# Grouping and order of the first two batches in a state-space and mixture-of-experts kernel

**Trace summary.** One profiled execution on the slowest core, in us unless ns is written; L12 is line 12 of the kernel. 1 busy time (PEld: TensorE's weight loads), 2 busy tenths in 40 slices (PEclk: granted clock), 3 DMA queues, 4 the chain that ended last, 5 costly groups with the idle time before them and its releaser, 6 DMA issues.

```text
span 614.8 us, 16562 instructions
## 1 busy us (share of the span) xinstructions
PE 576.0 (94%) x4661; PEld 496.8 (81%) x4662; DVE 421.0 (68%) x799; ACT 432.3 (70%) x780; POOL 425.0 (69%) x621
## 2 busy tenths in 40 slices
PE   2989888988789999999999999999999999999995
PEld 1666666677678998898898988989899898998984
DVE  5878997799988998865374655655546555564654
ACT  4888779948789968876667576675766757667570
POOL 2897796801165516888787887787787877778874
PEclk9979988998999999999999999999999999999998
DMA  8995887655320315312222222122111212111120
GB/s 311 411 365 180 284 283 233 224 188 177 138 61 21 121 35 181 130 60 66 62 85 77 76 66 63 50 75 68 55 61 52 77 38 71 61 55 35 52 65 13
DMA packets 33588, 72.63 MB, mean 118 GB/s; under 512 B 6520, under 2 KB 19089, under 8 KB 33553
## 3 DMA queue, kind: packets, MB, share of 16 engines
q1 hardware_dynamic: 21488, 46.67, 21.3%
q0 software_dynamic: 11232, 25.20, 13.3%
q10 hardware_dynamic: 832, 0.31, 0.2%
HBM read 50.64 MB, written 27.00 MB: 126 GB/s over the span
## 4 chain that ended last, share of the span: by engine, by line
PE 73%; DVE 11%; issue 6%; POOL 5%; ACT 2%; DMA 1%; DVEq 0%; SPq 0%; POOLq 0%; ACTq 0%
PE ps_bu L937 10%; PE ps_bu L938 10%; PE ps_bu L939 10%; PE ps_t L908 5%; PE ps_y L908 5%; PE ps_y L910 5%; PE ps_y L909 5%; PE ps_t L910 5%; PE ps_t L909 5%; PE ps_bu L760 3%; PE ps_y L776 2%; POOL out L509 2%; PE ps_t L742 2%; DVE area L1049 1%; PE ps_bu L819 1%
## 5 line engine op out<-in xcount | busy, mean ns | idle before, releaser
L1392 DVE SCALAR_TENSOR_TENSOR ring<-ring,h_scale 128x512 f16<-128x512 f32 x156 | 114.0, 750 | 84.6 <-ACT ring L702 80.5
L937 PE MATMUL ps_bu<-area,ring 128*128 x616 | 167.9, 273 | 0.3 <-issue 0.3
L938 PE MATMUL ps_bu<-area,ring 128*128 x616 | 167.9, 273 | 0.0
L939 PE MATMUL ps_bu<-area,ring 128*128 x616 | 167.9, 273 | 0.0
L702 ACT ACTIVATE ring<-ring,bwt 128x512 f16<-128x512 f32 x144 | 103.9, 722 | 27.5 <-ACT ring L694 27.5
L519 POOL DMA_INDIRECT work<-base_rows,idx_b x74 | 91.4, 1235 | 17.1 <-issue 15.1
L694 ACT ACTIVATE ring<-ps_t,b1t,inv_in 128x256 f32<-128x256 f32 x156 | 78.5, 555 | 33.9 <-PE ps_t L910 29.7
L471 POOL DMA_INDIRECT work<-xn_rows,idx_x x70 | 80.9, 1155 | 25.1 <-issue 24.5
L509 POOL DMA_INDIRECT out<-ring,idx_b x74 | 82.4, 1114 | 17.4 <-issue 12.4
L908 PE MATMUL ps_t<-work,area 128*128 128x256 f16 x312 | 85.1, 273 | 1.8 <-ACT work L603 1.7
L909 PE MATMUL ps_t<-work,area 128*128 128x256 f16 x312 | 85.0, 273 | 0.0
(11 more groups left out here) (297 smaller groups left out, 1080.9 us busy)
## 6 DMA issues: line engine op xcount, KB each, us to landing
ring<-L_ffn_W SPq DMA_DIRECT2D x14, 1024.0 KB, 6.5
xn_rows<-area SPq DMA_DIRECT2D x8, 1024.0 KB, 9.4
base_rows<-area SPq DMA_DIRECT2D x8, 1024.0 KB, 6.4
area<-L_attn_u SPq DMA_DIRECT2D x7, 1024.0 KB, 19.2
work<-L_ffn_W SPq DMA_DIRECT2D x3, 1024.0 KB, 5.5
area<-L_ffn_W SPq DMA_DIRECT2D x3, 1024.0 KB, 5.2
work<-base_rows,idx_b POOLq DMA_INDIRECT x74
out<-ring,idx_b POOLq DMA_INDIRECT x74
```

What stands on the lines that cost most here:

```text
L937: t.matmul(dst, hh, wh, start=(c == 0), stop=False)
L938: t.matmul(dst, hh, wl, start=False, stop=False)
L939: last = t.matmul(dst, hl, wh, start=False, stop=(c == C - 1))
L1392: v.scalar_tensor_tensor(out=hlo[p][:, cs], in0=h32[:, cs], scalar=h_scale[:, bass.ds(e, 1)], in1=hhi[p][:, cs], op0=ALU.mult, op1=ALU.sub ...
```

**Starting point.**

| quantity | before |
|---|---|
| time, median of 3 runs (lowest to highest) | 615.57 us (615.38 to 622.9) |
| profiled execution: its time, its span | 616.82 us, 614.8 us |
| TensorE busy | 576.0 us (94%) |
| ScalarE busy | 432.3 us (70%) |
| GpSimd busy | 425.0 us (69%) |
| VectorE busy | 421.0 us (68%) |
| chain that ended last, by engine | PE 73%; DVE 11%; issue 6%; POOL 5%; ACT 2% |

**Computes.**

```python
x  = u                                             # (16, 512, 256)
xn = layernorm(x)                                  # over the features
Bu = einsum('bld,nd->bln', xn, B_w)                # 64 states
lam = sigmoid(log_lambda)
h  = causal_convolution(lam[n] ** t, Bu)           # same as h[t] = lam * h[t-1] + Bu[t]
y  = einsum('bln,dn->bld', h, C_w) + D * xn
aff = (xn @ waff.T) / (norm(xn) * norm(waff))      # 8 experts
mask[e] = (argmax(aff) == e) & (rank of the token in its batch for e < cap)
ffn = sum_e( gelu((xn * mask[e]) @ W1[e] + b1[e]) @ W2[e] + b2[e] )
out = x + y + ffn
```

**Modification.**

- The first two batches, which were one group for mean and variance, are a group each: `GROUPS` starts with (0, 1), (1, 2), (2, 4).
- ScalarE's Exp for the decay `lam` comes ahead of the first square root, instead of behind the first transposed batch; `deviation(1)` comes ahead of `turned(0)`, and `normal(1)` behind it.
- The four late small loads (`d_bc`, `st_b2`, `st_b1`, `thr_bc`) go to SyncE's queue, behind the third load of `u`; they were in ScalarE's queue behind the four early ones.
- TensorE transposes the small weights ahead of the first batch, and forms the first batch's states ahead of the transposes of the second batch.
- TensorE runs 10 products that nothing reads ahead of the small weights, and 12 behind them (`unused`).
- VectorE takes the moments of batches 2 and 3 after it has prepared the small weights and the decay.

```diff
--- before.py
+++ after.py
@@ -265,13 +265,13 @@
         SUMS = (1, 2, 3, 4, 6, 7, 8, 9, 10, 11, 12, 14)
         HIGHS = (3, 4, 5, 6, 7, 8, 9, 11, 12, 13, 14, 15)
 
-        GROUPS = [(0, 2), (2, 4)] + [(g, g + 4) for g in range(4, B, 4)]
+        GROUPS = [(0, 1), (1, 2), (2, 4)] + [(g, g + 4) for g in range(4, B, 4)]
 
         def group_of(b):
             return [i for i, (b0, b1) in enumerate(GROUPS) if b0 <= b < b1][0]
 
         def group_at(b):
-            return {max(b0 - 2, 0): i for i, (b0, _) in enumerate(GROUPS) if i > 0}.get(b)
+            return {max(b0 - 2, 0): i for i, (b0, _) in enumerate(GROUPS) if i > 1}.get(b)
 
         def xn_free(eng, i):
 
@@ -319,6 +319,10 @@
             for b in range(2):
                 sp.dma_start(xu_(b), u_v[:, b, :]).then_inc(s[f"x_in{b}"], 16)
             u_in(1)
+            sp.dma_start(d_bc[:, :], D_w.partition_broadcast(P)).then_inc(s["p_late"], 16)
+            sp.dma_start(st_b2, b2).then_inc(s["p_late"], 16)
+            sp.dma_start(st_b1, b1.rearrange("e (c p) -> (e c) p", p=P)).then_inc(s["p_late"], 16)
+            sp.dma_start(thr_bc[:, :], threshold.partition_broadcast(P)).then_inc(s["p_late"], 16)
             u_in(2)
             raw_in(0)
             u_in(3)
@@ -558,10 +562,6 @@
             act.dma_start(st_w, waff).then_inc(s["p_early"], 16)
             act.dma_start(st_c[:, :, 1:NB], C_w.rearrange("(k p) n -> p k n", p=P)).then_inc(s["p_early"], 16)
             act.dma_start(lam[1:NB, 0:1], log_lambda).then_inc(s["p_early"], 16)
-            act.dma_start(d_bc[:, :], D_w.partition_broadcast(P)).then_inc(s["p_late"], 16)
-            act.dma_start(st_b2, b2).then_inc(s["p_late"], 16)
-            act.dma_start(st_b1, b1.rearrange("e (c p) -> (e c) p", p=P)).then_inc(s["p_late"], 16)
-            act.dma_start(thr_bc[:, :], threshold.partition_broadcast(P)).then_inc(s["p_late"], 16)
 
             def deviation(i):
                 cols = slice(GROUPS[i][0] * Q, GROUPS[i][1] * Q)
@@ -602,13 +602,14 @@
                 act.wait_ge(s["wsum_ok"], EARLY + 2)
                 a.copy(g_bc[:, 2 * i * D:(2 * i + 2) * D], zero_out(i)).then_inc(s["g_out"], 1)
 
-            deviation(0)
-            normal(0)
-            normal(1)
-            turned(0)
             act.wait_ge(s["p_early"], 4 * 16)
             act.wait_ge(s["consts"], 1)
             a.activation(lam[0:NB, 1:2], lam[0:NB, 0:1], ACT.Exp, scale=-1.0).then_inc(s["lam_exp"], 1)
+            deviation(0)
+            normal(0)
+            deviation(1)
+            turned(0)
+            normal(1)
             for b in range(B):
 
                 if group_at(b) is not None:
@@ -743,7 +744,12 @@
                                            xn_(b)[:, q * D + k * P:q * D + (k + 1) * P], ident[:])
                     last.then_inc(s["xt_ok"], 1)
 
-            turn(0)
+            def unused(n):
+
+                for _ in range(n):
+                    t.matmul(ps_y[:, 0:P], ident[:], ident[:], start=True, stop=True)
+
+            unused(10)
             pe.wait_ge(s["p_early"], 4 * 16)
             for k in range(K):
                 t.transpose(ps_bu1[:, k * N:(k + 1) * N], st_b[:, k * P:(k + 1) * P], ident[0:N, 0:N])
@@ -752,6 +758,8 @@
             for k in range(K):
                 last = t.transpose(ps_bu1[:, 384 + k * E:384 + (k + 1) * E], st_w[:, k * P:(k + 1) * P], ident[0:E, 0:E])
             last.then_inc(s["pe_const"], 1)
+            unused(12)
+            turn(0)
 
             def states_in(b):
                 pe.wait_ge(s["xt_out"], K * (b + 1))
@@ -791,11 +799,14 @@
 
             pe.wait_ge(s["dve_const"], 1)
             for b in range(B):
-                if b + 1 < B:
-                    turn(b + 1)
-                states_in(b)
                 if b == 0:
+                    states_in(0)
+                    turn(1)
                     constants()
+                else:
+                    if b + 1 < B:
+                        turn(b + 1)
+                    states_in(b)
                 if b > 0:
                     routed(b - 1)
                     if b < B - 1:
@@ -1092,12 +1103,10 @@
             def be_(x):
                 return x.rearrange("p (a e) -> p a e", a=1).to_broadcast([P, T, E])
 
-            moments(0)
-            link(moments(1))
+            link(moments(0))
             variance(0)
             rstd_of(0)
-            moments(2)
-            link(moments(3))
+            link(moments(1))
             variance(1)
             dve.wait_ge(s["pe_const"], 1)
             dve.wait_ge(s["consts"], 1)
@@ -1109,6 +1118,10 @@
             link(v.tensor_scalar(lam[0:NB, 2:3], lam[0:NB, 1:2], 1.0, None, ALU.add))
             link(v.reciprocal(lam[0:NB, 3:4], lam[0:NB, 2:3]))
             link(v.memset(lam[0:1, 3:4], 0.0))
+            rstd_of(1)
+            moments(2)
+            link(moments(3))
+            variance(2)
 
             def setup():
                 dve.wait_ge(s["pe_const"], 2)
@@ -1177,7 +1190,7 @@
                 if b == 1:
                     w_norms()
                     link(moments(7))
-                    variance(2)
+                    variance(3)
                 if b == 8:
                     dve.wait_ge(s["bmax_in"], 16)
                     v.tensor_reduce(bmax[:, E:2 * E], b1_all.rearrange("a (p e) -> a e p", e=E), AX.X, ALU.max).then_inc(s["bmax_used"], 1)
```

**Outcome.** The edit cost 0.7% of the run time.

| quantity | before | after |
|---|---|---|
| median, 20 executions each | 616.01 us | 620.14 us |
| ratio to before, 95% interval | | 1.007, 1.0052 to 1.0088 |
| profiled execution: its time, its span | 616.82 us, 614.8 us | 620.14 us, 618.0 us |
| TensorE busy | 576.0 us | 583.4 us |
| VectorE busy | 421.0 us | 420.8 us |

The change makes the kernel 0.7% slower. Executions of one kernel scatter (those of the kernel before went from 613.52 to 622.9 us), so medians and intervals are compared.

A forecast was written before the change was run, and what follows sets the result against it. VectorE, nearly full after the start, was taken as the bound: the first scan about 6 us earlier, of which 3 us, two thirds of VectorE's 4.4 us idle time, reach the end, giving 612.6 us, range 609 to 616 us.

The forecast's parts named there:

- the first batch is normalised from 8.8 us: Start, ScalarE: with its own group the first batch is normalised from perhaps 8.8 us instead of 9.59 us.
- The step's other half: Start, VectorE: a group of its own spares the first batch the second one's moments, about 1.5 us, before the square root.
- The other side: Early small loads landing at 10 us or later delay ScalarE's Exp and all batches by about 3 us; about 617 us.
- TensorE's order: Start, TensorE: small weights are already transposed, and the second batch's transposes no longer stand ahead of the states; no separate size.
- The first scan at 15.5 us: Start: the first scan moves from 21.70 us to about 15.5 us, not all of these 6 us passed on.
- The end moves with VectorE's idle time at the start: Whole kernel: the end gains about the VectorE idle time removed from the start; estimated 3 us of 4.4 us idle.
- Products that nothing reads make the state products short, 1.5 us: Start, TensorE: such products give the faster pace from the start; the first four state products, 3.39 us before, gain 1.5 us.
- GpSimd's first wait shrinks without effect on the end: Start, GpSimd: its 11.3 us wait for the last small load should shrink, but GpSimd isn't what ends last.
- the expert part keeps its length: Behind the start: the expert part keeps its length, so the change acts only in the first 24 us.
- the 3 us expected: Whole kernel: estimated gain of 3 us, two thirds of VectorE's 4.4 us idle between 12 and 24 us.

**Why the prediction was wrong.**

The prediction was 612.6 us, 3 us faster; measured were 620.14 us against 616.01 us, 0.7% slower.

**The step that failed: the first batch is normalised from 8.8 us.** The prediction took the second batch's moments off the path to the first square root and so had that root earlier than 8.24 us. It ran at 11.93 us, and ScalarE normalised from 13.24 us; the wait of the Exp in front of it stood in the forecast at nothing. The main cause of the slowdown is the Exp for the decay, which the change puts in front of the first square root on ScalarE's one stream, and which waits for the last of four small loads until 10.41 us, 5.80 us of idle time; then 1.28 us go to the square root's table. With the Exp moved up alone in the kernel before, nothing else changed, it took 620.62 us against 615.85 us. With the engines' order of the change kept but the third load of `u`, and all that SyncE issues after it, held back until the small loads had landed, these landed by 6.47 us, and the kernel took 616.09 us, the time of the kernel before (ratio 1.0006, 0.997 to 1.0043). The step's other half held: with the Exp moved behind the second square root, the group of its own let ScalarE normalise from 7.79 us, even earlier than forecast.

The Trainium skill, "ScalarE: Activation LUTs", section "Table sets: the hidden batching unit", has Exp and square root in different table sets, so that one after the other costs two loads. The trace agrees on the two loads, of 1.28 us each; the first ran at 3.33 us, within the wait, so only the second lay on the path. That page of the Trainium skill has about 2.7 us for a switch of sets, of which (section "What ACT_TABLE_LOAD costs") about 1.28 us are the load and the rest a drain. The trace agrees on the load and differs on the whole: the way from the Exp's end at 10.61 us to the root at 11.93 us took 1.32 us, and the measurement decides.

**The other side was named and weighed too lightly.** The prediction gave this very mechanism as the strongest way to a slower kernel: small loads at 10 us or later, 3 us lost, 617 us. Its condition came true at 10.41 us. Yet the forecast and its range, up to 616 us, left it out. The evidence lay in the profile of the kernel before: GpSimd waited until 16.27 us for the last small load of the same queue, and nothing there showed an early load in use before 13.68 us. Timeline of that kernel:

```profile
13.68 0.47 PE L749 MATMUL ps_bu<-ident,ring 64*128 64x64 f32 x2
...
16.27 1.85 POOL L419 TENSOR_SCALAR work<-d_bc,work 128x256 f32<-128x256 f32 x4 [11.33 <-DMA thr_bc<-L_ffn_affinity_threshold]
```

TensorE's row stands behind the first batch in its stream, so it says nothing of the landing; with the Exp alone moved up in that kernel, its wait ended at 11.58 us. The 3 us were near: the loss is 3.2 us in the profiled executions and 4.1 us by the medians. But 3 us on 615.57 us are 618.6 us, and the 617 us don't follow from them.

Why the small loads are late was shown too: with less of SyncE's loads in flight they came 3.9 us earlier. The Trainium skill, "DMA: Bandwidth & Descriptors", section "Queues, rings and completion order", says that each DMA engine takes the queues that have work for it in turn. The landing times, 10.41 and 6.47 us, agree with loads that share their engines; in what portions they take turns no run here shows.

**TensorE's order was counted as pure gain, and it waits for the same load.** The prediction had the small weights transposed already when the first batch arrives. TensorE idled for them until 10.43 us, fell from 1.00 to 0.50 of full clock, the lower of its two levels, and ran its 12 products that nothing reads behind them in 5.49 us, so that the first batch was transposed at 17.04 us. With the Exp moved behind the second square root, the root ran at 6.48 us, but the kernel only came down to 618.6 us, for the first batch's transposes still ran at 16.57 us. Taking all 22 products that nothing reads out as well gave 617.49 us, not to be told from the kernel before. Taking them out with the Exp still in front gave 620.23 us, no gain: they bind second.

**The first scan at 15.5 us.** It came at 25.41 us, and even with the small loads early at 20.75 us, 1 us before the old 21.70 us instead of 6. The states were ready at 15.71 us then; the prediction overlooked that VectorE has the third group's moments and root, and the moments of the fifth batch, ahead of that scan, in one stream.

**The end moves with VectorE's idle time at the start.** The change itself fits this premise: VectorE had done 26.92 us of work by 40 us instead of 30.14 us, 3.2 us less, and the span grew by 3.2 us. With the Exp behind the second square root it doesn't fit, 3.1 us less work and a span only 0.9 us longer, so the premise is no rule.

**Products that nothing reads make the state products short, 1.5 us.** This term held: 1.93 us instead of 3.39 us, and 3.71 us with the products taken out of the changed kernel. But the idle time came back ahead of the third batch. With the small loads early, TensorE waited 3.51 us there, ran at 0.50 of its clock, and lost the gain again (3.62 us for the second batch's states, against 1.88 us before). Filling that gap with 14 more products brought the second scan 2.4 us forward and made the kernel no faster, 621.44 us by the median; what its executions lose later is open.

**GpSimd's first wait shrinks without effect on the end, and the expert part keeps its length.** The first wait shrank from 11.3 us to 8.5 us, and the end came no earlier; its effect alone no run shows. The expert part kept its length: its first product came 3.26 us later, and the span was 3.2 us longer.

No run reached the 3 us expected. Repairing the main cause brought the change back to the old time. That the rest went to VectorE's order and to TensorE's clock is read from the traces and not shown by a run: VectorE's order was never changed, and with the clock held at the gap the time didn't fall.

**What to carry to other kernels.**

Before an operation is moved to the front of an in-order stream, ask when its last input lands, from a wait in the trace that this load ended, and price everything behind it in that stream. A load that nobody waits for may be late at no cost, and becomes the critical path by a mere change of order. Holding the bulk behind the small loads can be worth more than moving the work: here it gave back 4.05 us, and moving the Exp back 1.5 us. And when two engines wait for the same load, undoing one of the two waits gives back only part.

**What the runs showed of the hardware.**

- Four small loads, 0.14 MB in all, issued by 3.24 us, took until 10.41 us beside the stream of `u` and the weights, and until 6.47 us when the third load of `u` and all behind it waited for them.
- Products that nothing reads ran at whichever level was granted: 12 of them took 5.49 us at 0.50 of full clock behind an idle wait, and 2.94 us at full clock where the small loads came early. They didn't always raise the clock in time: the 5.49 us lie almost wholly at the lower level (0.50 up to 17.10 us).
- Fourteen products placed in a gap kept full clock over that gap (1.00 between 18 and 21.5 us, against 0.79 without them), and the lower level returned some 12 us later, 0.51 between 33 and 37 us. The kernel before has it at this place too, 0.69 between 33 and 37 us and 0.50 between 37 and 41 us, so the products needn't be its cause.
- Going from Exp to square root on ScalarE cost 1.32 us from the one's end to the other's start, 1.28 us of it the table load; a table load ahead of a waiting instruction ran before the wait ended (3.33 us, with the wait until 10.41 us).
